# Linear attention: work moved between GpSimd, ScalarE and VectorE, and one fetch of each tile issued within the expert blocks

**Profiler page.** One profiled execution on the slowest core, in us unless ns is written; L12 is line 12 of the kernel. 1 busy time (PEld: TensorE's weight loads), 2 busy tenths in 40 slices (PEclk: granted clock), 3 DMA queues, 4 the chain that ended last, 5 costly groups with the idle time before them and its releaser, 6 DMA issues. The chain is left out here.

```text
span 727.4 us, 11627 instructions; the slowest of 8 cores (690.9 to 727.4 us)
## 1 busy us (share of the span) xinstructions
PE 620.6 (85%) x4477; PEld 379.9 (52%) x4477; DVE 494.4 (68%) x734; ACT 351.3 (48%) x464; POOL 361.8 (50%) x249
## 2 busy tenths in 40 slices
PE   0599889999999999995879999996259678769996
PEld 0477446666667677772345555554135455434453
DVE  5599862687876678882159888886587746867423
ACT  1543334577756577771034444446271532244773
POOL 0244372464655566400715788887368978600000
PEclk9889988888888899998768888886659889999999
DMA  7595073787778789953813555554096321010000
GB/s 236 159 290 172 7 196 89 245 285 245 284 249 293 245 276 327 323 179 112 240 44 102 158 158 155 156 159 143 23 304 221 115 74 36 0 60 2 3 3 30
DMA packets 44061, 116.38 MB, mean 160 GB/s; under 512 B 7779, under 2 KB 8675, under 8 KB 39520
## 3 DMA queue, kind: packets, MB, share of 16 engines
q1 hardware_dynamic: 35040, 89.90, 38.2%
q0 software_dynamic: 8960, 25.67, 11.9%
HBM read 99.30 MB, written 19.43 MB: 163 GB/s over the span
## 5 line engine op out<-in xcount | busy, mean ns | idle before, releaser
L673 POOL DMA_INDIRECT ex_xg<-rows_scratch,m_tokens x64 | 121.4, 1897 | 104.5 <-PE bank L824 82.4
L763 DVE SCALAR_TENSOR_TENSOR ex_wl<-m_ex_stage,ex_wh 128x2048 f16<-128x2048 f32 x32 | 73.4, 2294 | 22.9 <-ACT ex_wh L694 18.0
L65 PE MATMUL bank<-ex_xT,ex_wh 128*128 128x256 f16 x256 | 74.9, 293 | 0.0
L66 PE MATMUL bank<-ex_xT,ex_wh 128*128 128x256 f16 x256 | 74.9, 293 | 0.0
L67 PE MATMUL bank<-ex_xT,ex_wl 128*128 128x256 f16 x256 | 74.9, 293 | 0.0
L1738 DVE TENSOR_REDUCE m_mx<-bank 128x1 f32<-128x512 f32 (+2 forms) x96 | 49.2, 552 | 29.0 <-PE bank L1849 17.0
L1008 POOL DMA_INDIRECT la_parts<-y_scratch,m_slots x48 | 60.5, 1261 | 14.0 <-issue 13.4
L694 ACT ACTIVATE ex_wh<-m_ex_stage 128x2048 f16<-128x2048 f32 x32 | 60.9, 1902 | 4.1 <-PEq L242 4.1
L65 PE MATMUL bank<-ex_wh,ex_hh 128*128 128x512 f16 x128 | 52.6, 411 | 0.0
L66 PE MATMUL bank<-ex_wl,ex_hh 128*128 128x512 f16 x128 | 52.6, 411 | 0.0
L67 PE MATMUL bank<-ex_wh,ex_hl 128*128 128x512 f16 x128 | 52.6, 411 | 0.0
(11 more groups left out here) (301 smaller groups left out, 1610.6 us busy)
## 6 DMA issues: line engine op xcount, KB each, us to landing
m_ex_stage<-in_WE SPq DMA_DIRECT2D x34, 1024.0 KB
y_scratch<-ex_y SPq DMA_DIRECT2D x32, 512.0 KB
m_x<-in_x SPq DMA_DIRECT2D x16, 256.0 KB, 3.5
la_side<-in_w1T SPq DMA_DIRECT2D x8, 512.0 KB
la_side<-in_w2T SPq DMA_DIRECT2D x8, 512.0 KB
m_stage<-in_w1T SPq DMA_DIRECT2D x4, 1024.0 KB, 10.6
m_stage<-in_w2T SPq DMA_DIRECT2D x4, 1024.0 KB, 12.5
rows_scratch<-ln_xt SPq DMA_DIRECT2D x8, 256.0 KB, 2.2
```

Of the source, the lines that this page charges most:

```text
L65: pe.matmul(out, w_hi, x_hi, start=start, stop=False, **kw)
L66: pe.matmul(out, w_hi, x_lo, start=False, stop=False, **kw)
L673: pool.indirect_dma_start(xg[:, t % XR, :], None, m.rows_dram, bass.IndirectOffsetOnAxis(ap=m.tokens[:, at:at + 1], axis=0), **bound).then ...
L763: dve.scalar_tensor_tensor(wl[:, i % WR, :], stage[:, i % SR, :], WS, wh[:, i % WR, :], ALU.mult, ALU.subtract).then_inc(w_lo, 1)
```

**Starting point.**

| | us |
|---|---|
| time, median of 3 runs | 705.72 (705.08 to 726.92) |
| profiled execution, span of the slowest core (core 2) | 727.4 |
| spans of the 8 cores in it | 690.9 to 727.4 |
| mean granted clock, core 0 / core 2 | 0.935 / 0.852 |
| PE / DVE / ACT / POOL busy on core 2 | 620.6 / 494.4 / 351.3 / 361.8 |
| POOL, fetches of expert rows (L1008), 48 | 60.5 |
| DVE, combine (L1179), 48 | 37.0 |

**Task.**

```python
q = jax.nn.elu(apply_rope(q)) + 1.0
k = jax.nn.elu(apply_rope(k)) + 1.0
kv = jnp.einsum('bhncd,bhnce->bhnde', kc, vc)
scum = jnp.cumsum(kv, axis=2)
zcum = jnp.cumsum(kc.sum(axis=3), axis=2)
num = jnp.einsum('bhncd,bhnde->bhnce', qc, scum)
den = jnp.einsum('bhncd,bhnd->bhnc', qc, zcum)[..., None] + 1e-06
out = gc * (num / den)
s = out @ ow + ob
...
g = _silu(_L0_ffn_ref(xn, ...))
x = x + s * g
xn = _layernorm(x, axis=-1)
```

**Modification.**

- The slots of a token are sorted, highest first, so that its sixth lies in one of the first 27 experts. These sixth rows of all 8 tiles are fetched within the expert stage, once those 27 blocks are stored, into eight places that are free by then; five fetches are left for each tile.
- The state is laid out by heads (4 x 33 columns), with a denominator column for each head. ScalarE copies its diagonal blocks into an SBUF buffer that was zeroed once, four copies for each half; VectorE's masked copy and the mask's load are gone.
- silu(x) is computed as x/2 (1 + tanh(x/2)): ScalarE takes the tanh, VectorE the rest, the half is in the output projection's scale. ScalarE's sigmoid and the small Exp that followed it are gone.
- The low half of the attention output moves from GpSimd to VectorE, and so does the last tile's residual.
- The order of steps within VectorE's and ScalarE's queues is changed to match.

```diff
+EARLY = 1
+SURE = (E - K + 1) * BS
...
-    dve.tensor_scalar(m.slots[:, :, :], k.top[:, :, 0:K], float(SLOTS), -1.0, ALU.min, ALU.add)
-    then(dve.scalar_tensor_tensor(m.gates[:, :, :], k.top[:, :, 0:K], float(SLOTS), k.gates[:, :, :], ALU.is_le,
-                                  ALU.mult))
+    for ks, last in ((slice(0, K - EARLY), SLOTS), (slice(K - EARLY, K), SURE)):
+        dve.tensor_scalar(m.slots[:, :, ks], k.top[:, :, ks], float(last), -1.0, ALU.min, ALU.add)
+        ins = dve.scalar_tensor_tensor(m.gates[:, :, ks], k.top[:, :, ks], float(last), k.gates[:, :, ks], ALU.is_le,
+                                       ALU.mult)
+    then(ins)
     dve.tensor_tensor(m.more_gates[:, :, :], k.gates[:, :, :], m.gates[:, :, :], ALU.subtract)
-    dve.tensor_scalar(m.more_slots[:, :, :], k.top[:, :, 0:K], float(SLOTS + 1), float(-SLOTS - 1), ALU.max,
-                      ALU.add)
+    dve.tensor_scalar(m.more_slots[:, :, :], k.top[:, :, 0:K], -1.0, None, ALU.add)
...
-        y_dram = m.y_more_dram if further else m.y_dram
+        y_dram = m.y_dram[SLOTS:] if further else m.y_dram[:SLOTS]
...
+            if not further:
+                sure = SURE // BS
+                for i in range(2):
+                    pool.wait_ge(stored[i], 16 * ((sure - i + 1) // 2))
+                for j in range(NJ):
+                    pool.indirect_dma_start(m.early(j), None, m.y_dram[:SURE],
+                                            bass.IndirectOffsetOnAxis(ap=m.slots[:, j, K - 1:K], axis=0)
+                                            ).then_inc(m.early_loaded, 16)
...
+        HW = DK + 1
+        W = HG * HW
+        NP = K - EARLY
...
-            sp.dma_start(mask[:, :], m.d["block_mask"]).then_inc(loaded, 16)
...
 
                 if j >= 2:
                     pool.wait_ge(added, K * (j - 1))
-                for k in range(K):
-                    pool.indirect_dma_start(parts[:, j % 2 * K + k, :], None, m.y_dram,
+                for k in range(NP):
+                    pool.indirect_dma_start(parts[:, j % 2 * NP + k, :], None, m.y_dram[:SLOTS],
                                             bass.IndirectOffsetOnAxis(ap=m.slots[:, j, k:k + 1], axis=0)
                                             ).then_inc(part_loaded[j % 2], 16)
...
-            def low(j):
-                pool.wait_ge(ao_hi, j + 1)
-                pool.tensor_tensor(aol[:, j % 2], ag[:, :, :], aoh[:, j % 2], ALU.subtract).then_inc(ao_lo, 1)
-
-            def silu_of(j):
-                pool.wait_ge(sig_done, j + 1)
-                pool.tensor_tensor(silu[:, j % 2, :], silu[:, j % 2, :], m.acc[:, j, :], ALU.mult).then_inc(silu_done, 1)
-
             def add_x(j):
                 pool.wait_ge(o_biased, j + 1)
                 pool.wait_ge(silu_done, j + 1)
                 pool.wait_ge(m.x_loaded[j], 32)
                 pool.tensor_tensor(m.x[:, j, :], m.x[:, j, :], s[:, j % 2, :], ALU.add).then_inc(x_added, 1)
 
-            pool.memset(v[:, :, :, P:W], 1.0).then_inc(ones_set, 1)
+            pool.memset(v[:, :, :, :, DK:HW], 1.0).then_inc(ones_set, 1)
+            pool.memset(S[:, :, :, :, :], 0.0).then_inc(ones_set, 1)
             fetch(0)
             fetch(1)
             nc.clear_and_free_semaphores(m.past)
             for j in range(NB):
                 if j + 1 < NB:
                     sines(j + 1)
-                if j:
-                    low(j - 1)
                 if j and j + 1 < NB:
                     fetch(j + 1)
                 if j >= 2:
                     add_x(j - 2)
-                if j:
-                    silu_of(j - 1)
-            low(NB - 1)
-            silu_of(NB - 1)
             add_x(NB - 2)
-            add_x(NB - 1)
 
         @block.scalar
         def _(act):
...
                     act.wait_ge(o_mm, j - 1)
                 act.activation(aoh[:, j % 2], ag[:, :, :], ACT.Copy).then_inc(ao_hi, 1)
 
-            def sigmoid(j):
+            def tanh_of(j):
+
                 act.wait_ge(added, K * (j + 1))
                 if j >= 2:
-                    act.wait_ge(o_gated, j - 1)
-                act.activation(silu[:, j % 2, :], m.acc[:, j, :], ACT.Sigmoid).then_inc(sig_done, 1)
-
-                act.activation(ahead[:, j:j + 1], m.gate_bias[:, 0:1], ACT.Exp)
+                    act.wait_ge(silu_done, j - 1)
+                act.activation(tanh[:, j % 2, :], m.acc[:, j, :], ACT.Tanh, scale=0.5).then_inc(tanh_done, 1)
+
+            def state(j, h):
+
+                act.wait_ge(kv_done, 2 * j + h + 1)
+                if j:
+                    act.wait_ge(num_done, 2 * (j - 1) + h + 1)
+                else:
+                    act.wait_ge(ones_set, 2)
+                for i in range(HG):
+                    rows_of = slice(i * DK, (i + 1) * DK)
+                    ins = act.activation(
+                        S[rows_of, h, :, i, :].rearrange("p (b c) e -> p b c e", b=2),
+                        m.bank[rows_of, KV:KV + 2, 0:2 * W].rearrange("p b (c h e) -> p b c h e", h=HG, e=HW)[:, :, :, i, :],
+                        ACT.Copy)
+                ins.then_inc(state_set, 1)
 
             act.wait_ge(loaded, 16 * LOADS)
             exps(0)
                 act.wait_ge(qT_mm, j + 1)
                 act.activation(qT[:, :, :], m.bank[:, QT_BANK, :].rearrange("p (c t) -> p c t", c=DC),
                                ACT.Copy).then_inc(qT_sb, 1)
+                state(j, 0)
                 if j:
                     high(j - 1)
+                state(j, 1)
+                if j:
+                    tanh_of(j - 1)
                 if j + 1 < NB:
                     exps(j + 1)
-                if j:
-                    sigmoid(j - 1)
                 for half in range(2):
                     side_sum(2 * j + half)
             high(NB - 1)
-            sigmoid(NB - 1)
+            tanh_of(NB - 1)
 
         @block.vector
         def _(dve):
...
-            def state(j, h):
-                dve.wait_ge(kv_done, 2 * j + h + 1)
-                sums = m.bank[:, KV:KV + 2, 0:2 * W].rearrange("p b (c e) -> p b c e", e=W)
-                to = S[:, h].rearrange("p (b c) e -> p b c e", b=2)
-                heads = mask[:, :].rearrange("p (h e) -> p h e", e=DK)[:, :, 0]
-                dve.tensor_tensor(to[:, :, :, 0:P], sums[:, :, :, 0:P],
-                                  mask[:, :].unsqueeze(1).unsqueeze(1).broadcast_to([P, 2, 2, P]), ALU.mult)
-                dve.tensor_tensor(to[:, :, :, P:SW], sums[:, :, :, P:W].broadcast_to([P, 2, 2, HG]),
-                                  heads.unsqueeze(1).unsqueeze(1).broadcast_to([P, 2, 2, HG]),
-                                  ALU.mult).then_inc(state_set, 1)
-
             def divide(j):
                 dve.wait_ge(num_done, 2 * j + 2)
-                out = m.bank[:, NUM:NUM + 2, 0:2 * SW].rearrange("p b (c e) -> p b c e", e=SW)
-                dve.tensor_scalar(rden[:, :, :, :], out[:, :, :, P:SW], 1e-6, None, ALU.add).then_inc(den_eps, 1)
+                out = m.bank[:, NUM:NUM + 2, 0:2 * W].rearrange("p b (c h e) -> p b c h e", h=HG, e=HW)
+                for i in range(2):
+                    ins = dve.tensor_scalar(rden[:, i], out[:, i, :, :, DK], 1e-6, None, ALU.add)
+                ins.then_inc(den_eps, 1)
                 dve.wait_ge(den_eps, j + 1)
                 dve.reciprocal(rden[:, :, :, :], rden[:, :, :, :]).then_inc(den_inv, 1)
                 dve.wait_ge(den_inv, j + 1)
                 to = ao[:, :].rearrange("p (b c h e) -> p b c h e", b=2, c=2, h=HG)
                 for i in range(2):
                     ins = dve.scalar_tensor_tensor(
-                        to[:, i], out[:, i, :, 0:P].rearrange("p c (h e) -> p c h e", h=HG), AS,
+                        to[:, i], out[:, i, :, :, 0:DK], AS,
                         rden[:, i].unsqueeze(3).broadcast_to([P, 2, HG, DK]), ALU.mult, ALU.mult)
                 ins.then_inc(divided, 1)
 
 
             def combine(j):
 
-                dve.wait_ge(part_loaded[j % 2], 16 * K * (j // 2 + 1))
+                dve.wait_ge(part_loaded[j % 2], 16 * NP * (j // 2 + 1))
+                if j == 0:
+                    dve.wait_ge(m.early_loaded, 16 * NJ)
                 for k in range(K):
                     if k:
                         dve.wait_ge(added, K * j + k)
-                    dve.scalar_tensor_tensor(m.acc[:, j, :], parts[:, j % 2 * K + k, :], m.gates[:, j, k:k + 1],
+                    part = parts[:, j % 2 * NP + k, :] if k < NP else m.early(j)
+                    dve.scalar_tensor_tensor(m.acc[:, j, :], part, m.gates[:, j, k:k + 1],
                                              m.acc[:, j, :], ALU.mult, ALU.add).then_inc(added, 1)
+
+            def low(j):
+                dve.wait_ge(ao_hi, j + 1)
+                dve.tensor_tensor(aol[:, j % 2], ag[:, :, :], aoh[:, j % 2], ALU.subtract).then_inc(ao_lo, 1)
+
+            def silu_of(j):
+
+                dve.wait_ge(tanh_done, j + 1)
+                if j >= 2:
```

(69 more changed lines are left out.)

**After the run.** New time over old: 1.0241, so slower.

| | before | after |
|---|---|---|
| time, median | 705.94 us (4 runs) | 723.82 us (4 runs, 719.74 to 725.96) |
| ratio, 95% interval | 1 | 1.0241 (1.0214 to 1.0267) |
| profiled execution, slowest core | 727.4 us (core 2) | 723.9 us (core 5) |
| one core at an average granted clock of 0.905 or more, median | 698.2 us | 716.6 us |
| one tile in the loop of linear attention, mean of seven | 17.5 us | 19.9 us |

A forecast was written before the change was run, and what follows sets the result against it. It took GpSimd to bound the loop at clock 1.00 and TensorE at a lower clock. Savings of 5 us in the loop, 1.7 at the head and 4.3 at the tail sum to 11 us, giving 694 us, range 684 to 704.

The forecast's parts named there:

- The step that failed: Loop: VectorE keeps some 16 us of work and becomes the limit with short waits, about 16.8 us a tile at clock 1.00.
- the place of the last tile's low half behind the combines: Tail: the last low half now stands behind six combines, counted within the net 4.3 us saved there.
- VectorE's work at 16 us a tile: Loop: VectorE gives up two state copies of 0.85 us each and takes on about as much, keeping some 16 us.
- GpSimd as the limit, 5 us in the loop: Loop: 3.9 us a tile off GpSimd saves 10 us over seven tiles, or 0 where TensorE limits; half taken, 5 us.
- The head, 1.7 us: Stage start: ten fetches instead of twelve before the first sine product save 2.5 us, clearing the state costs 0.8; 1.7 us.
- The tail, 4.3 us: Stage end: about 1.5 us of VectorE replaces GpSimd's last steps, ScalarE's last qT copy skips two table loads; net 4.3 us.
- The early fetches, said to cost nothing: Expert stage: the early fetches run while GpSimd has nothing to do, so they cost nothing.
- The sum, 11 us: Whole kernel: 5 us in the loop, 1.7 at the head and 4.3 at the tail, 11 us saved.
- The rival named: Loop: lower clock from denser TensorE work and ScalarE's short copies lose 2 us a tile, 714 us; no separate chance given.

**Why the prediction was wrong.**

The forecast was 694 us, 684 to 704, with 0.05 for slower by over 2%; the kernel took 723.8 us, 2.4% slower. The range missed by 20 us.

**The main cause.** VectorE empties the PSUM bank of the output projection in `bias_o`, and TensorE needs the same bank for the k projection of a later tile. The change put `bias_o` behind the tile's six combines. With that, from the fourth tile on, combines, `bias_o`, k projection and the bias of q and k run strictly one after the other. TensorE waited 24.1 us in five tiles for `bias_o` on one core, and VectorE 23.1 us for the k projection; a tile took 19.9 us instead of 17.5, and 22.6 instead of 18.3 among the last four of the stage. With the one step put back ahead of the combines, one core (median of those at an average granted clock of 0.905 or more, as in all that follows) took 694.7 us instead of 716.6, less than the 698.2 us of the kernel before. The same move made alone in the kernel before took a core from 698.2 to 725.0 us. That settles it from both sides.

**The step that failed.** The prediction said that VectorE would keep some 16 us of work a tile "and becomes the limit, with short waits". It added up the work of each engine and took the largest sum for the length of the tile. The waits are no shorter than the order of the queues makes them, and the diff showed the reordering: `bias_o` moved below `combine`. In the kernel, TensorE's `project` waits for `o_biased` ahead of the k projection. With the times of the trace before, the ring could be summed: on core 0 some 12 us from the bias of q and k to the first combine (408.25 us to 402.18 + 18.2), 4.7 of combines, 0.7 of `bias_o`, 2.6 to 3.1 of k projection, together over 20 us against the 18.2 of the tile before and the 16.8 forecast. Moving `bias_o` alone in the kernel before gave 23.1 us for each of the last four tiles, more than this sum, as the k projection after its wait ran in part or wholly at 1.2 GHz and took up to 4.9 us. The prediction looked at the place of the last tile's low half behind the combines, but not at this step.

**The second cause.** VectorE's combines read two operands from SBUF, and the change moved GpSimd's residual steps beside them. Five combines took 6.00 us there and 3.89 us where GpSimd did nothing. With the residual steps narrowed to 8 columns, a core fell from 716.6 to 702.6 us. The prediction put VectorE's work at 16 us a tile, from a trace in which the combines lay beside GpSimd's fetches and took 4.68 us for six, and saw no price in moving the steps. That term was too small: with the order put back VectorE was busy 17.5 us a tile. The combines took some 2 us more, and the low half that the change gave it took 1.76 us beside GpSimd's sine product, against 0.68 us elsewhere. The Trainium skill, SBUF — State Buffer, section "SBUF: two separate sides", says that a VectorE operation with two SBUF inputs and a GpSimd operation that reads SBUF exclude each other for a whole instruction. By that rule one product of 1.28 us and part of the sum would be lost to waiting, and the trace agrees: of the five combines two took 1.98 and 1.63 us, the other three 0.75, which is 2.1 us more.

**GpSimd as the limit, 5 us in the loop.** The prediction took GpSimd as what set the tile before at clock 1.00, so that 3.9 us less of its work would bring the tile from 18.2 to 16.8 us, with VectorE as the next limit. The gain is there once the order is put back: seven tiles fell from 122.5 to 115.9 us, 6.7 us where the prediction had 5, and VectorE was then the limit, at 19.7 of 20 us. But 4.6 of these us came in the first three tiles; each of the last four took 17.7 us instead of 18.3, and not 16.8. With the residual steps narrowed as well they took 15.8. No run took work off GpSimd alone, so its part in the gain is argued and not shown by itself.

**The head, 1.7 us.** The prediction let the first sine product come 1.7 us earlier, with two fetches fewer ahead of it. It came 16.4 us after the stage's first memset before (mean of the same four cores as for the tiles) and 15.4 after (eight cores): 1.0 us. The first bias of q and k, which it needs, came 12.1 and 12.6 us after that memset, ranging from 8 to 18 us over the eight cores of either kernel, so what of the gain reached the loop cannot be read. On four of the eight cores before, the product followed this bias after 1.4 us, and the fetches did not hold it back at all.

**The tail, 4.3 us.** The prediction had this saved at the end of the stage, with GpSimd's last steps replaced by shorter ones of VectorE. From the last bias of q and k to the next stage it took 43.0 us before and 42.1 after, 0.9 us less. With `bias_o` put back ahead of the combines it was 43.7: the six combines of the last tile but one took 8.4 us with four residual steps beside them, and everything behind them in VectorE's queue came later; ScalarE's state copy in turn stood behind the copy of the high half (`high`), which waits for VectorE's gate, and TensorE waited 5.1 us for it. With the residual steps narrowed as well it took 38.7, 4.3 us less than before; but that kernel also leaves most of GpSimd's last residual steps out, so that this is the size forecast is not a proof of it.

**The early fetches, said to cost nothing.** From the first to the last store of the expert results it took 184.9 us before, 187.1 after and 187.4 with the order put back. In the kernel before with only `bias_o` moved, which has no early fetches, it took 186.4 on three cores. Two of these us may be the fetches' or nobody's; it was not tried by itself and stays open.

**The sum, 11 us.** With the order put back a core was 3.5 us faster than before (694.7 against 698.2), not 11: 6.7 us shorter in the loop, 0.7 longer in the tail, 2.5 longer in the expert stage. That its 694.7 lies next to the forecast of 694 is chance, since the forecast was for the slowest core of an execution, for which the kernel before takes 705.9.

**The rival named.** The prediction's way to a slower kernel was a lower granted clock and ScalarE's short copies, 714 us. Four short copies for each state cost less on ScalarE than the same four on VectorE: given to VectorE, with `bias_o` still behind the combines, they took the core from 716.6 to 734.7 us. With `bias_o` put back and the copies on ScalarE a core took 694.7 us, so they do not explain the loss either. The clock was lower, 0.83 to 0.91, but because TensorE waited and not because its work was denser: in the kernel with the order put back, TensorE worked 18.2 of 20 us at clock 1.00 where the changed kernel had 15.0 to 16.4 at 0.83 to 0.91.

**What to carry to other kernels.**

When a diff changes the order of steps within an engine's queue, list for each moved step who waits for it, reuse of a PSUM bank included, and add up the ring through all engines that closes over one iteration. The length of a loop is the longest ring, not the fullest engine; a step of 0.7 us placed behind 4.7 us of others cost 27 us here. When work moves in time on GpSimd, look at which VectorE steps now lie beside it: here those with two SBUF operands took up to 2.05 us instead of 0.75, while the bias of q and k, which reads PSUM, took 1.22 us beside a residual step as elsewhere.

**What the runs showed of the hardware.**

- A VectorE operation of 128x512 f32 with both operands in SBUF takes 0.75 us alone, and some take up to 2.05 us beside a GpSimd operation of 1.27 us; GpSimd's own sum then takes 1.60 instead of 1.27. A subtraction of the same size with an f16 result takes 0.68 us alone and 1.76 beside GpSimd's sine products. The two costs, of order and of contention, added up within 0.7 us.
- In the tile shown, TensorE stood idle for 4.66 us and its next eight matmuls started 0.43 us apart, at 1.2 GHz, before the spacing fell to 0.22 us: 3.4 us for eight instead of 1.7. The wait of 4.7 us cost 6.4.
- Copying four blocks of 32x132 f32 from PSUM takes 1.13 us on ScalarE and 1.20 on VectorE; VectorE's masked copy of all 128 partitions before, in two steps, took 0.68 and 0.17.
